# Two expert layers: coefficients broadcast through DRAM in place of selector matmuls, and the first layer weighed on GpSimd

## The diff under test

In both mixtures the bf16 split and the selector matmuls are gone. The fp32 coefficients are transposed, copied to SBUF, stored to DRAM, and read back by transfers that repeat an expert's row on 64 partitions (first mixture) or on all 128, five experts to a transfer and four buffers in turn (second mixture). In the first mixture GpSimd, not VectorE, weighs, with three buffers of hidden and weighed tiles in place of two; the router's parts for the next sequence move to earlier steps, with its normalization two sequences ahead. In the second mixture VectorE still weighs, from SBUF now, and the biases take one fp32 matmul with the coefficients in place of three in bf16. The hardware loops of both mixtures are written out. The diff at its core:

```diff
+class RouterToAll(Router):
+
+
+    def __init__(self, nc, ctx, name, *args):
+        super().__init__(nc, ctx, name, *args)
+        self.kept = nc.dram_tensor(name + "_coefs_kept", (SEQS, self.E, TOK), FP32, kind="Internal").ap()
+
+    def coefs_as(self, sb):
+        self.coefT = [sb(f"coefT{i}", [P, TOK], FP32) for i in range(2)]
+
+    def coef_signals(self, sem):
+        self.coef_stored = sem("coef_stored")
+
+    def split_coefs(self, dve, b):
+        T = 2 * TILES + 2
+        dve.wait_ge(self.top_done, T * b + 2 * TILES + 1)
+        dve.tensor_tensor(self.coef[:, :, :], self.probs[:, :, 0:self.E], self.left[:, :, 0:self.E], ALU.subtract)\
+           .then_inc(self.top_done, 1)
+
+    def move_parts(self, pe, b):
+        pe.wait_ge(self.top_done, (2 * TILES + 2) * (b + 1))
+        for t in range(TILES):
+            mm = pe.transpose(self.bank[0:self.E, t * P:(t + 1) * P], self.coef[:, t, :], self.ident[:, :])
+        mm.then_inc(self.coef_moved, 1)
+
+    def move_coef(self, act, b, p):
+        act.wait_ge(self.coef_moved, b + 1)
+        if b >= 2:
+            act.wait_ge(self.coef_stored, X_LOAD * (b - 1))
+        act.activation(self.coefT[p][0:self.E, :], self.bank[0:self.E, :], ACT.Copy).then_inc(self.coefT_done, 1)
+
+    def keep(self, sp, b):
+        p = b % 2
+        sp.wait_ge(self.coefT_done, b + 1)
+        sp.dma_start(self.kept[b, :, :], self.coefT[p][0:self.E, :]).then_inc(self.coef_stored, 16)
+        sp.wait_ge(self.coef_stored, X_LOAD * (b + 1))
...
+    DEEP = 3
...
-        selectors = sb("selectors", [P, E * D], BF16)
+        coefs = sb("coefs", [P, PAIRS, TOK])
         tanh_gate = sb("tanh_gate", [P, 2, TOK])
         gated = sb("gated", [P, 2, TOK])
-        hidden = sb("hidden", [P, 2, TOK])
-        weighed = sb("weighed", [P, 2, TOK])
+        hidden = sb("hidden", [P, DEEP, TOK])
+        weighed = sb("weighed", [P, DEEP, TOK])
...
+            @block.sync
+            def _(sp):
+                for b in range(SEQS):
+                    r.keep(sp, b)
+                    for i in range(PAIRS):
+                        if b >= 1:
+                            sp.wait_ge(weighed_done, (b - 1) * PAIRS + i + 1)
+                        for half in range(2):
+                            sp.dma_start(coefs[half * D:(half + 1) * D, i, :],
+                                         r.kept[b, 2 * i + half:2 * i + half + 1, :].to_broadcast([D, TOK]))\
+                              .then_inc(slot_loaded[i], 16)
...
+                def weigh(b, i):
+                    n, m = b * STEPS + i, b * PAIRS + i - 1
+                    pool.wait_ge(hidden_done, n + 1)
+                    pool.wait_ge(slot_loaded[i - 1], 2 * 16 * (b + 1))
+                    if n >= DEEP:
+                        pool.wait_ge(summed, n + 1 - DEEP)
+                    pool.tensor_tensor(weighed[:, n % DEEP, :], hidden[:, n % DEEP, :], coefs[:, i - 1, :], ALU.mult)\
+                        .then_inc(weighed_done, 1)
+
+                def body(b, p):
+                    last = b == SEQS - 1
                     if last:
                         next_front.norm.take_power(pool, 0)
                         next_front.second_power(pool, 0, first=True)
+                    weigh(b, 1)
+                    weigh(b, 2)
+                    if last:
                         next_front.norm.take_power(pool, 1)
                     else:
                         r.split_x(pool, b + 1, 1 - p)
-                    if not first:
+                    weigh(b, 3)
+                    if b >= 1:
                         norm_out.take_power(pool, b - 1)
+                    if b + 2 < SEQS:
+                        r.norm.take_power(pool, b + 2)
+                    weigh(b, 4)
+                    if b >= 1:
                         add(b - 1)
...
-                with pool.Fori(0, (SEQS - 4) // 2) as pair:
-                    b = 2 * pair + 1
-                    body(b, 1)
-                    body(b + 1, 0)
-                body(SEQS - 3, 1)
-                body(SEQS - 2, 0, next_last=True)
-                body(SEQS - 1, 1, last=True)
+                for b in range(SEQS):
+                    body(b, b % 2)
+                    if b == 0:
+                        prepare_pool(pool)
...
-                def body(b, p, first=False, last=False, second=False):
+                def body(b, p):
+                    first, last = b == 0, b == SEQS - 1
                     for i in range(STEPS):
+                        tanh(b, p, i, first)
                         if not last and i == 0:
-                            r.normalize(act, b + 1)
-                        if not first and i == 3:
-                            out_apply(b - 1, 1 - p, second)
-                        tanh(b, p, i, first)
-                        if not first and i == 0:
-                            r.move_coef(act, b, p)
-                        if not last and i == 1:
                             r.move_xT(act, b + 1, 1 - p)
-                        if not last and i == 3:
+                        if not last and i == 2:
                             r.exponents(act, b + 1)
+                        if not last and i == 4:
+                            r.move_coef(act, b + 1, 1 - p)
+                        if b + 2 < SEQS and i == 4:
+                            r.normalize(act, b + 2)
...
+                        if not first and i == 4:
+                            out_apply(b - 1, 1 - p, b == 1)
...
-                def spread(b, p, i, first):
-                    m = b * PAIRS + i - 1
-                    if i == 1:
-                        pe.wait_ge(r.coefT_done, b + 1)
-                    if not first or i >= 2:
-
-                        pe.wait_ge(weighed_done, m)
-                    pe.matmul(coef_bank[:, :], selectors[:, (i - 1) * P:i * P], r.coefT[p][:, :], start=True, stop=True)\
-                      .then_inc(coef_spread, 1)
...
-                        if not first and i == 0:
-                            r.move_parts(pe, b)
-                        if i >= 1:
-                            spread(b, p, i, first)
+                        if not last and i == 0:
+                            r.move_x(pe, b + 1)
                         if not last and i == 1:
-                            r.move_x(pe, b + 1)
-                        if not last and i == 2:
                             r.take_logits(pe, b + 1)
                         if last and i == 3:
                             next_front.move_x(pe, 0)
+                        if not last and i == 4:
+                            r.move_parts(pe, b + 1)
...
-                    if i == 0 and not first:
-
-                        dve.wait_ge(summed, n - 1)
+                    if n >= DEEP:
+                        if i == 0:
+                            dve.wait_ge(summed, n + 1 - DEEP)
+                        else:
+                            dve.wait_ge(weighed_done, weighed_by(n - DEEP))
                     out = weighed if i == 0 else hidden
-                    dve.scalar_tensor_tensor(out=out[:, s, :], in0=gated[:, s, :], scalar=0.5,
+                    dve.scalar_tensor_tensor(out=out[:, n % DEEP, :], in0=gated[:, s, :], scalar=0.5,
                                              in1=up_bank[s][:, :], op0=ALU.mult, op1=ALU.mult)\
                        .then_inc(hidden_done, 1)
-                    if i >= 1:
-                        m = b * PAIRS + i - 1
-                        dve.wait_ge(hidden_done, n + 1)
-                        dve.wait_ge(coef_spread, m + 1)
-                        if not first or i >= 2:
-
-                            dve.wait_ge(summed, n - 1)
-                        dve.tensor_tensor(weighed[:, s, :], hidden[:, s, :], coef_bank[:, :], ALU.mult)\
-                           .then_inc(weighed_done, 1)
...
+                        if not last and i == 1:
+                            r.shift(dve, b + 1)
+                        if not last and i == 2:
+                            r.choose(dve, b + 1)
+                        if not first and i == 3:
                             out_moments(b - 1, 1 - p)
-                        if not last and i == 2:
-                            r.shift(dve, b + 1)
-                        if not last and not next_last and i == 3:
+                        if b + 2 < SEQS and i == 3:
                             r.take_moments(dve, b + 2)
-                        if not last and i == 3:
-                            r.choose(dve, b + 1)
...
+    def spread(self, sp, n):
+        b, g = n // (self.E // self.GROUP), n % (self.E // self.GROUP)
+        experts = self.r.kept[b, g * self.GROUP:(g + 1) * self.GROUP, :].rearrange("(a e) k -> a e k", a=1)
+        sp.dma_start(self.coef_slots[n % self.SLOTS][:, :, :], experts.to_broadcast([P, self.GROUP, TOK]))\
+          .then_inc(self.slot_loaded[n % self.SLOTS], 16)
...
+            @block.sync
+            def _(sp):
+                def spread(n):
```

(142 more changed lines are left out.)

109 lines of the change are left out of this document (32 added, 77 removed).

## The computation

```python
def first_experts(x):
    shared = (silu(x @ shared_gate) * (x @ shared_up)) @ shared_down
    probs = softmax(x @ router)
    coef = probs where it is one of the token's 2 largest, else 0      # (tokens, 8)
    h = silu(einsum('th,ehd->etd', x, gate)) * einsum('th,ehd->etd', x, up)
    return einsum('eth,te->th', einsum('etd,edh->eth', h, down), coef) + shared

def second_experts(x):
    shared = relu(x @ sW1 + sb1) @ sW2 + sb2
    probs = softmax(x @ router_W + router_b)
    coef = probs where it is one of the token's 3 largest, else 0      # (tokens, 15)
    h = relu(einsum('nd,edh->neh', x, eW1) + eb1)
    return einsum('ned,ne->nd', einsum('neh,ehd->ned', h, eW2) + eb2, coef) + shared
```

## The kernel as it stood

| what | value |
|---|---|
| time, median of 3 (lowest to highest) | 935.94 us (934.67 to 937.14) |
| the profiled execution: time, span | 936.26 us, 934.5 us |
| busy in the span: PE, DVE, ACT, POOL | 744.7, 695.0, 500.8, 428.4 us |
| mean granted clock of TensorE | 0.905 |
| DMA over the span | 22.48 MB, 24 GB/s |
| the store of the output, 2048 KB, issue to landing | 8.7 us |

### One profiled run, no edit

The page is one execution under the profiler, slowest core; times in us unless marked ns, Lnnn a source line. Parts: engine busy times, 40 slices in busy tenths (PEclk is TensorE's granted clock), DMA queues, the critical chain, the costliest instruction groups (busy, mean ns, idle before and its releaser), DMA issues. The chain is left out here.

```text
span 934.5 us, 17593 instructions
## 1 busy us (share of the span) xinstructions
PE 744.7 (80%) x5888; PEld 534.3 (57%) x5888; DVE 695.0 (74%) x1918; ACT 500.8 (54%) x971; POOL 428.4 (46%) x455
## 2 busy tenths in 40 slices
PE   3586888987854688889567888786699999999993
PEld 1265666766643577667434455454466666666671
DVE  5565887787745988888478999987677788778862
ACT  4243555554434334343416666665477767777771
POOL 7433565555544623222333455544364455445542
PEclk9588999999975889988779999987799999999996
DMA  5414332223050000000000000000000000000003
GB/s 143 91 32 89 72 68 54 53 53 63 5 131 0 1 1 1 0 0 1 0 1 0 1 1 0 1 1 1 1 1 0 1 1 1 0 0 0 1 1 90
DMA packets 31641, 22.48 MB, mean 24 GB/s; under 512 B 6302, under 2 KB 30540, under 8 KB 31564
## 3 DMA queue, kind: packets, MB, share of 16 engines
q1 hardware_dynamic: 31564, 21.50, 10.7%
HBM read 6.41 MB, written 2.10 MB: 9 GB/s over the span
## 5 line engine op out<-in xcount | busy, mean ns | idle before, releaser
L1283 POOL TENSOR_TENSOR re_weighed_low<-re_weighed,re_weighed_high 128x512 fp32r<-128x512 f32 x64 | 86.4, 1350 | 110.1 <-ACT re_weighed_high L1343 108.3
L265 POOL TENSOR_SCALAR_AFFINE_SELECT at_probs<-at_probs 128x512 f32<-128x512 f32 x128 | 81.0, 635 | 105.2 <-ACT at_probs L360 104.1
L580 DVE TENSOR_REDUCE at_neg_max<-bank 128x4 f32<-128x512 f32 x128 | 86.2, 686 | 57.8 <-PE bank L451 56.8
L360 ACT ACTIVATE at_probs<-bank 128x512 f32<-128x512 f32 x128 | 75.8, 595 | 93.7 <-PE bank L477 93.5
L1476 DVE TENSOR_TENSOR re_weighed<-re_hidden,bank 128x512 f32<-128x512 f32 x120 | 81.4, 683 | 57.1 <-ACT re_hidden L1331 43.8
L1331 ACT ACTIVATE re_hidden<-bank,b 128x512 f32<-128x512 f32 x128 | 87.7, 685 | 32.5 <-PE bank L858 29.9
L1343 ACT ACTIVATE re_weighed_high<-re_weighed 128x512 fp32r<-128x512 f32 x120 | 75.3, 628 | 28.5 <-DVE re_weighed L1476 27.3
L1414 PE MATMUL bank<-re_weighed_high,re_high_w 128*128 128x512 f32 x128 | 72.7, 568 | 2.8 <-DVE re_weighed_low L1283 2.3
L856 PE MATMUL bank<-rer_x_high,high_w 128*128 128x512 f32 x128 | 55.9, 437 | 8.5 <-PEq L1717 8.5
L446 PE MATMUL bank<-at_mask,ident_bf 128*128 128x512 bf16 x128 | 52.3, 409 | 11.4 <-DVE at_neg_max L580 7.7
L477 PE MATMUL bank<-at_q_rows,at_k_rows 128*128 128x128 bf16 x512 | 49.6, 221 | 8.0 <-DMA at_q_rows<-at_max_partsT 7.1
(11 more groups left out here) (317 smaller groups left out, 2057.1 us busy)
## 6 DMA issues: line engine op xcount, KB each, us to landing
at_q_rows<-at_q SPq DMA_DIRECT2D x48, 128.0 KB
at_k_rows<-at_k SPq DMA_DIRECT2D x48, 128.0 KB
out<-x_tokens SPq DMA_DIRECT2D x1, 2048.0 KB, 8.7
w<-in_L_ffn_eW SPq DMA_DIRECT2D x2, 960.0 KB
at_q_rows<-at_max_partsT SPq DMA_DIRECT2D x48, 8.0 KB, 2.3
x_tokens<-in_L_attn_x SPq DMA_DIRECT2D x1, 256.0 KB, 2.6
gate<-in_L_ffn_experts_gate SPq DMA_DIRECT2D x1, 256.0 KB, 9.7
up<-in_L_ffn_experts_up SPq DMA_DIRECT2D x1, 256.0 KB, 11.2
```

Source lines behind the costliest of these rows:

```text
L265: pool.affine_select(out=slot, in_=slot, compare_op=ALU.is_ge, fill=0.0, base=0, pattern=[[0, GROUP], [1, P]], channel_multiplier=-1)\
L360: act.activation(probs[:, n % PROBS, :], key_bank[u % 2][:, :], ACT.Exp, scale=SCALE)\
L580: dve.tensor_reduce(neg_max[:, t, g * GROUP:(g + 1) * GROUP], score_bank[u % 2][:, :].rearrange("p (j k) -> p j k", k=P), AX.X, ALU.max, n ...
L1283: engine.tensor_tensor(weighed_low[:, s, :], source[:, i % HIDDEN, :], weighed_high[:, s, :].bitcast(FP32), ALU.subtract).then_inc(done, 1)
```

## Timing with the edit

Change in run time: -1.2%.

The changed kernel takes 924.66 us (921.0 to 926.49) against 935.91 us for the kernel before, a ratio of 0.9875 with a 95% interval of 0.9842 to 0.9908. The forecast was 896 us, 870 to 922.

What follows compares the result with a forecast made beforehand. TensorE was taken to bound the second mixture, no engine being full in the first. Gains of about 25 and 18 us sum to 43, from 936 to 893; first sequences and layer borders gaining less, it said 896 us, 870 to 922.

Steps and rivals of the forecast that it cites:

- 25 us in the second mixture: Second mixture: a sequence falls from 30.47 to 27.3 us, 3.2 less, about 25 us over the layer.
- 18 us in the first: First mixture: a sequence falls from 17.67 to 15.2 us, 2.5 less, about 18 us over the layer.
- what the removed selector matmuls are worth: Second mixture: 15 selector matmuls gone, some 3.5 us a sequence, leaving TensorE about 26 us.
- VectorE would stay near 23 us: Second mixture: ScalarE and VectorE need about 23 us each a sequence, against TensorE's 26.
- VectorE's 45 us of spare time in 190: Second mixture: VectorE, weighing from SBUF beside GpSimd, may slow, but has 45 us to spare in 190.
- TensorE's own work: First mixture: with the selectors off it, TensorE's own work is about 13 us a sequence.
- the bubble: First mixture: ScalarE's normalization and output norm, back to back ahead of the next tanh, should leave a bubble; sequence 15.2 us.
- 17.67 us was read as a sequence of before: First mixture, kernel before: a sequence takes 17.67 us, TensorE waiting nearly 2 us in each for split coefficients.
- the strongest way to the slower side: Second mixture: 3.9 MB of transfers a sequence fit in 17 us, or take 36 at 110 GB/s; slower, chance 0.10.
- the 110 GB/s of the forecast's warning: Second mixture: at 110 GB/s a sequence's transfers take 36 us and the kernel about 960 us.

## Review

### Why the prediction was wrong

The forecast was 896 us by two terms, 25 us in the second mixture and 18 us in the first. The change brought 11.3 us, from 935.91 to 924.66 us, and neither term came as forecast.

**The second mixture: the term was 25 us and came out at -2 us.** The forecast read TensorE as the bound and saw rightly what the removed selector matmuls are worth: TensorE's busy time in a sequence fell from 29.4 to 26.7 us. The step that failed is that VectorE would stay near 23 us and off the path: the forecast saw that its weighing from SBUF might slow, and dismissed it with VectorE's 45 us of spare time in 190. The weighing rose from 0.68 to 0.99 us on average, 120 times, 37 us in all, because with both operands in SBUF it stands still behind GpSimd's 512-column instruction where that began before it. That is 4.7 us a sequence, less than the 7 us that the spare time comes to, and yet it cost the whole gain: the weighing lies on the chain to ScalarE's rounding and TensorE's second product. ScalarE's wait for it grew from 27.3 to 52.3 us over the layer, and with VectorE at 27.6 us the sequence stayed at 30.7 us. With PSUM operands and everything else left, a weighing took 0.68 us, a sequence 27.4 us and the kernel 899.63 us. With SBUF operands and GpSimd's instruction cut to 32 of 512 tokens, a weighing took 0.72 us and the kernel 897.85 us. This hold-up of VectorE by GpSimd, 25 us of kernel time, is the main cause of the missing gain.

The Trainium skill says this outright: by its page "SBUF — State Buffer", section "Who interferes with whom", a VectorE instruction with two SBUF inputs contends with a GpSimd instruction that reads SBUF. The trace agrees: a weighing that started 0.6 us after such an instruction had started took 1.77 us, and ended 0.54 us after GpSimd did. By the section "🔬 SBUF: two separate sides" of the Trainium skill's same page, whichever of the two starts first has the shared port pair for its whole instruction. The trace agrees for GpSimd's instructions on 512 columns and not for those on four: six weighings that ran wholly inside such a one, of 1.45 to 1.47 us, took 0.68 us. By the same section of the Trainium skill's page, DMA does not contend with the engines. The trace agrees: a weighing took 0.99 us with the 26 MB of later transfers or without them.

**The first mixture: the term was 18 us; the sequences that it was worked out for gained nothing.** Two steps failed, TensorE's own work, put at 13 us, and the bubble, put at about 2 us, of a 15.2 us sequence. TensorE's busy time in a sequence at the whole clock was 14.8 us, against 14.5 before: the selector matmuls gone did not show in it. With the input norm earlier it was still 14.5 us; why is open. The forecast's 13 us rests on 110.92 us busy of 140, a window that ran 18 us past the layer's end. As to the bubble, the forecast saw that ScalarE would do the input norm and the output norm one behind the other ahead of a tanh. In fact VectorE and GpSimd also do theirs one behind the other ahead of it; TensorE waited 2.6 us for the normalized input, the next first tanh came later still, and a sequence took 18.79 us. With the input norm moved three steps earlier on VectorE, and one on ScalarE, it took 16.8 us and the kernel 916.16 us. A smaller error went with it: 17.67 us was read as a sequence of before from two rows, but the six repeated sequences of before took between 16.3 and 20.2 us, 18.65 on average, the longest at a granted clock of 0.83.

**What did bring the 11.3 us was not in the forecast.** The kernel before let GpSimd fill the selectors of the second mixture between two sequences of the first, and VectorE's small work stood beside it: that one sequence took 28.0 us. In the changed kernel, without selectors, it takes 17.9 us. With the fill alone dropped from the kernel before, it took 23.0 us and the kernel 926.79 us against 935.25 us beside it, some three quarters of the change's gain. The rest of the change shortened that sequence by another 5.1 us and lost 4.5 us in the repeated sequences and in the second mixture. So the work that it took away, four weighings fewer on VectorE and four selector matmuls fewer on TensorE in a sequence of the first mixture, brought some 2 us on balance as it was placed (924.66 against 926.79 us).

**What was right:** the transfers, named as the strongest way to the slower side, held nothing up. One of 1280 KB landed in 9.1 us (median), which is 144 GB/s; the 110 GB/s of the forecast's warning was assumed, and no run shows it for these transfers. With GpSimd's instruction cut the same transfers ran under sequences of 26.3 us. Whether they would hold up shorter ones was not tried. The second mixture's term was also right but for the failed step: with PSUM operands a sequence took 27.4 us where 27.3 was forecast. With PSUM operands and the earlier input norm together the kernel took 891.84 us; that this lies near the forecast is partly chance, since it holds the fill's 8.5 us or so, which the forecast did not, and less from the first mixture's sequences than forecast (16.8 us where 15.2 was).

### What to carry to other kernels

Before an operand is moved from PSUM to SBUF, look at what GpSimd does in the same stretch: a VectorE instruction that then has two SBUF operands is to be costed with GpSimd's wide instructions beside it, not with its own mean from PSUM. Spare time of an engine, averaged over a stretch, does not pay for a delay that lies on the chain: here 4.7 us a sequence within 7 us of spare time cost the whole gain. Taking matmuls off the busiest engine pays only as far as the next engine's new time allows, so work out that one's new time too. And date every sequence of a layer, not two of them: one long sequence (28 us among 18) can be most of what a change removes.

### What the runs showed of the hardware that had not been expected

A VectorE instruction on 32 columns can take 4.43 us where it takes 0.19 us alone: in the kernel before without the fill, GpSimd's subtraction over 2048 columns ran beside it.

```profile
312.26 4.50 POOL L881 TENSOR_TENSOR low_w<-w,high_w 128x2048 fp32r<-128x2048 f32 x1
...
312.37 4.43 DVE L801 TENSOR_TENSOR swr_coef_rest<-swr_coef,swr_coef_parts 128x32 f32<-128x32 f32 x1
```

That split of the coefficients is gone in the changed kernel, which may be why its second sequence is shorter still; no run shows it alone.

An instruction with one tensor operand can be held up too: in the kernel before, a cast of 32 columns beside GpSimd's fill took 1.78 us (0.18 us in other sequences) and a scaling of 128 columns beside GpSimd's subtraction took 4.50 us (0.28 us alone). The Trainium skill's page "SBUF — State Buffer", section "Who interferes with whom", names the cast and tensor_scalar, which the scaling is, among those that can use the port pair shared with GpSimd, if their operands meet its conditions; the two durations agree.

GpSimd is held up in turn: its low part over 512 columns takes 1.27 us at least, and took 1.82 us where VectorE's low part, with two SBUF operands, had begun 0.01 us before it. And with one of its two inputs in PSUM VectorE's weighing was free of it: against a PSUM bank none of 120 weighings took more than 0.69 us.
